# Sequence 0's keys and values from all experts, its first attention between the tiles, and w3's last chunk with full rows

## The chip, the cores and the metric

One core of one Trainium2 chip runs the whole program. The metric is the device time of one execution in microseconds (us); lower is better. Engines: PE (TensorE, matmuls; its weight loads are listed as PEld), DVE (VectorE), ACT (ScalarE), POOL (GpSimd) and SP (SyncE, which issues most DMAs).

## The reference

B = 16 sequences of 128 tokens, width 256, 16 heads of width 16. Two parts follow each other, each with a gated residual.

```python
# cross attention: every row of ctx goes through the weights of its own bucket (8 experts)
K_all = einsum('nd,edk->enk', kf, Wk_b);  V_all = einsum('nd,edk->enk', vf, Wv_b)
Kf = K_all[buckets, rows];  Vf = V_all[buckets, rows]
attend = (query_times[:, :, None] - key_times[:, None, :] < 0) | key_padding_mask
x = x + tanh(g_xattn) * (softmax(where(attend, Q K^T / sqrt(dk), NEG_INF)) V @ Wo + bo)   # Q from layernorm(x)

# feed-forward part: all 128 rows of a sequence, ordered by a router's score, in a causal attention,
# then rmsnorm and silu(h2 W1) * (h2 W2) W3, with DFF = 682
x = x + tanh(g_ffn) * ffn(layernorm(x))
```

## The kernel before

**Routing.** Each of the 2048 rows of `ctx` belongs to one of 8 experts. The rows are sorted by expert into NTILE = B + E - 1 = 23 tiles of 128 rows; a tile holds rows of one expert only. DVE turns the buckets into one-hot rows (L1082), PE counts with two matmuls (L755, L756), DVE works out each row's slot (L1090 to L1137), PE makes the table of which row stands at which place with 16 matmuls (L761), DVE sums it up (L1140), and POOL gathers the rows of each tile from DRAM with one indirect DMA per tile (L488).

**Tiles.** For each tile PE turns the rows (`turn_tile`, L768, two f32 transposes), ACT copies them (`copy_ctx`, L608), PE multiplies by the expert's weights (`project_tile`, L780, two f32 matmuls of 512 columns, each of which the trace shows as two records), ACT copies the result (L616), and SP stores it to `kv_sorted` in DRAM. The weights `wkv_sb`, 4 MB, come in one DMA (L390). SP waits for the gather of tile 4 (L396) before it issues the time rows, the padding rows and, between the stores, the other loads. When all tiles are stored, POOL can gather the keys and values of a sequence back (`gather_kv`, L501).

**Queries.** DVE makes all masks of the first attention (L1375, L1377), the statistics of all rows (L1383), and the normalised rows (L1394). PE turns them (`turn_xn`) and projects them (`queries`, L801), in four portions AHEAD: 0 to 6 behind the last tile, 7 to 9 in step -1, 10 and 11 in the middle of step 0 and 12 to 15 behind it. ACT copies both.

**Steps.** `pipeline` runs steps n = -1 to 18 on every engine, each with its own order written out by hand. Step n does the first attention of sequence n (`has.x`), the second of n - 1 (`has.y`), the feed-forward of n - 2 (`has.f`), stores n - 3 (`has.o`), and prepares the keys and scores of n + 1 (`has.next`). Steps 3 to 14 are a loop over two; step 16 is `last_y`, step 17 on PE `last_f`. Engines wait for each other by semaphores, so in steps -1 and 0, where only the x part exists, PE waits for the other engines in turn. The scores of a sequence are made twice: once with queries on the partitions, to find the maximum (`first_scores`, then DVE's reduction L1177 and `split_max`), once turned, from which the maximum is subtracted (`subtract_max`) before ACT's exponentials. `products` (L822) multiplies 32 rows at a time; `weigh_values` (L842) writes 32 columns at a time; POOL prepares operands for them (`split`, L523).

**w3.** `ff_down(i, m)` (L867) multiplies two of the six chunks of `hidden` by `w3_pad`. DFF = 682 is laid out over 6 x 128 = 768 rows, so that the last chunk (n = 5) has 64 rows, and `rows` takes only these. UP_HOME = (2, 0, 1), so that it is in `ff_down(0, ...)`, which stands just ahead of `first_scores` in a step. In steps 15 to 17 there are no first scores, and the calls of `ff_down` follow closer on each other.

Of the kernel before, what the change touches and what calls it, by code (L numbers as in the profile page):

```python
# [34 lines left out]
NTILE = B + E - 1  # L35
# [20 lines left out]
AHEAD = (range(0, 7), range(7, 10), range(10, 12), range(12, B))  # L56
TILE_BITS = P.bit_length() - 1

# [7 lines left out]
def pipeline(eng, step, last_y=None, last_f=None):  # L66

    for n in range(-1, FULL[0]):
        step(n, n % NS)
# [24 lines left out]
def build(nc, x, ctx_in, times, times_t, bucket_t, pad, pad_t, g_x, g_f, wq, wkv, wo, bo,  # L94
          w_router, wqkv_t, wout_t, g1, g2, w1t, w2t, w3t, out):
    stack = ExitStack()
    with stack:
# [146 lines left out]
        junk = late[:, 11 * D:12 * D]  # L244
        h2_t = late[:, 12 * D:13 * D].rearrange("p (k m) -> p k m", k=KC)
# [3 lines left out]
        tile_kv = [t[:, j * 2 * D:(j + 1) * 2 * D] for t in (flat_x, flat_y) for j in range(4)]  # L249
# [24 lines left out]
        rows_loaded = sem("rows_loaded")  # L274
        wq_loaded = sem("wq_loaded")
# [3 lines left out]
        wkv_loaded = sem("wkv_loaded")  # L279
# [108 lines left out]
        def _(sp):  # L388
            sp.dma_start(bucket_i[:, :], bucket_t).then_inc(bucket_loaded, 16)
            sp.dma_start(wkv_sb[:, :, :, :].rearrange("p a e n -> p (a e n)"), wkv).then_inc(wkv_loaded, 16)  # L390
# [6 lines left out]
            sp.dma_start(time_rows[:, :], times.rearrange("(a b) t -> a (b t)", a=1).to_broadcast([P, B * P])).then_inc(rows_loaded, 16)  # L397
            sp.dma_start(pad_rows[:, :], pad.rearrange("(a b) t -> a (b t)", a=1).to_broadcast([P, B * P])).then_inc(rows_loaded, 16)
            for i in range(NTILE):
                if i in (1, 3, 5, 7):  # L400
                    four = slice(2 * (i - 1), 2 * (i - 1) + 4)
                    sp.dma_start(x_all[:, four, :], x[four, :, :].rearrange("b p d -> p b d")).then_inc(x_loaded[i // 2], 16)
                if i == 9:
                    sp.dma_start(wq_sb[:, :, :], wq.rearrange("(k p) n -> p k n", p=P)).then_inc(wq_loaded, 16)
# [6 lines left out]
            sp.wait_ge(dve_const, 2)  # L411
            sp.dma_start(w1_pad[:, :, 0:DFF], w1t.rearrange("(k p) n -> p k n", p=P)).then_inc(ffw_loaded, 16)
# [5 lines left out]
            def step(n, p, full=False):  # L418
# [4 lines left out]
                if has.next:  # L423
                    if not full:
                        sp.wait_ge(qx_t_ready, n + 2 if n < 1 else B)
                    at_least(sp, turnedx_ready, n + 1)
                    sp.dma_start(qx_t[:, :, :], q_all[:, bass.ds(n + 1, 1), :, :].rearrange("p a k m -> p (a k) m")
                                 ).then_inc(qx_moved, 16)

            pipeline(sp, step)  # L430
# [6 lines left out]
        def _(pool):  # L437
            pool.memset(before_b[:, :], 1.0).then_inc(pool_const, 1)
# [16 lines left out]
                      allow_small_or_imprecise_dtypes=True).then_inc(routing_consts, 1)  # L455
            pool.memset(ident[:, :], 0.0).then_inc(pool_const, 1)
# [29 lines left out]
            for i in range(NTILE):  # L486
                at_least(pool, ctx_gathered[i % NG], 16 * (i // NG))
                pool.indirect_dma_start(out=tile_ctx[:, i, :], out_offset=None, in_=ctx_in,  # L488
                                        in_offset=bass.IndirectOffsetOnAxis(ap=tile_index[:, i:i + 1], axis=0)
                                        ).then_inc(ctx_gathered[i % NG], 16)  # L490

            def gather_kv(b):
# [5 lines left out]
                pool.wait_ge(kv_index_ready, b + 1)  # L498
                at_least(pool, pool_carried, b)
# [5 lines left out]
            def spread_v(b):  # L505
                pool.wait_ge(kv_gathered, 16 * b + 16)
# [21 lines left out]

            pool.wait_ge(powx_asked, 1)
            pool.tensor_tensor(powx_out[:, :], powx_in[:, :], half_row[:, :], ALU.pow).then_inc(powx_ready, 1)  # L530
            pool.wait_ge(bias_ready, 1)
            for b in range(B):
                pool.wait_ge(xn_ready, b + 1)
                pool.tensor_tensor(x_all[:, b, :], x_all[:, b, :], bias_row[:, :], ALU.add).then_inc(x_ready, 1)
# [908 lines left out]
```

## Time and profile before

| | |
|---|---|
| median of the runs | 466.11 us (465.8 to 466.46, 3 runs) |
| the profiled execution | 464.57 us, its span 462.7 us |
| granted TensorE clock, mean of the span | 1.000 |
| PE busy | 425.4 us, 92% of the span |
| DVE busy | 334.5 us, 72% |
| ACT busy | 277.2 us, 60% |
| POOL busy | 180.7 us, 39% |

The span runs from the first to the last instruction; the rest of an execution's time, 1.87 us here, lies around it. Times in views are from the span's start. In the page's picture of 40 slices of 11.6 us, PE shows 0 and 3 tenths in the first two and 9 tenths in most of the others. A row of a timeline that says x4 is four instructions merged; the value in brackets is the idle time of the engine ahead of them and what ended it. In the waits, the largest idle times of PE are single ones in the first 120 us.

### The profile page before, as it was taken

How to read it: one execution, taken by the hardware profiler on the slowest of the kernel's cores; microseconds unless marked ns; L12 is line 12 of the kernel's file. 1: busy time of each engine (PE TensorE's matmuls, PEld its weight loads, DVE VectorE, ACT ScalarE, POOL GpSimd, SP SyncE). 2: the span in 40 equal slices, each digit the busy share in tenths (PEclk: the TensorE clock that was granted, in tenths of full speed). 3: DMA queues.
4: the chain of work that ended last, by engine and by line, in shares of the span. 5: the costliest groups of instructions: out<-in, count | busy, mean ns of one | idle time of the engine just before them, and what ended most of it. 6: DMA issues, size and time to landing. Idle time of an engine off the chain costs nothing.

```text
span 462.7 us, 11713 instructions
## 1 busy us (share of the span) xinstructions
PE 425.4 (92%) x4128; PEld 319.0 (69%) x4128; DVE 334.5 (72%) x958; ACT 277.2 (60%) x588; POOL 180.7 (39%) x392
## 2 busy tenths in 40 slices
PE   0399998987799999999999999999999999999897
PEld 0144447764577878787777878777787787877676
DVE  6329770456778778797878787879797887878552
ACT  1044444545576767677676777676767676765231
POOL 5577663243534344342434343433343433320200
PEclk9999999999999999999999999999999999999999
DMA  8499956100001010101000000000010101000000
GB/s 310 128 282 382 329 179 212 35 19 18 24 13 36 14 40 8 45 0 45 20 25 23 23 23 23 23 23 23 23 34 11 34 11 45 0 13 1 12 1 24
DMA packets 16528, 29.31 MB, mean 63 GB/s; under 512 B 3054, under 2 KB 10392, under 8 KB 16248
## 3 DMA queue, kind: packets, MB, share of 16 engines
q1 hardware_dynamic: 12968, 21.51, 13.4%
q0 software_dynamic: 2384, 7.21, 5.4%
q10 hardware_dynamic: 1152, 0.28, 0.3%
q8 instruction: 15, 0.25, 0.2%
q14 instruction: 9, 0.07, 0.1%
HBM read 18.76 MB, written 8.13 MB: 58 GB/s over the span
## 4 chain that ended last, share of the span: by engine, by line
PE 84%; DVE 5%; DMA 3%; issue 3%; ACT 2%; POOL 2%; POOLq 0%; DVEq 0%
PE bank L863 18%; PE bank L822 14%; PE bank L872 11%; PE bank L780 9%; PE bank L801 7%; PE bank L842 7%; PE bank L850 6%; PE bank L969 3%; PE bank L814 3%; PE bank L768 2%; PE bank L835 2%; PE bank L808 2%; DMA kv_raw<-kv_sorted,kv_index 1%; PE bank L828 1%; ACT probsx L635 1%
## 5 line engine op out<-in xcount | busy, mean ns | idle before, releaser
L640 ACT ACTIVATE bank<-shut_now 128x512 f32<-128x512 bf16 x112 | 65.8, 600 | 55.1 <-DVE maxx_pad L1177 35.7
L863 PEld LDWEIGHTS bank<-tile_ctx,w_pad 128*128 128x128 f32 x704 | 82.2, 192 | 12.2 <-issue 7.2
L863 PE MATMUL bank<-tile_ctx,w_pad 128*128 128x128 f32 x704 | 89.4, 280 | 0.5 <-ACT tile_ctx L666 0.5
L1177 DVE TENSOR_REDUCE maxy_pad<-bank 128x4 f32<-128x512 f32 x64 | 39.8, 685 | 31.1 <-PE bank L822 31.1
L872 PE MATMUL bank<-w_pad,tile_ctx 128*128 128x256 f32 x192 | 55.0, 403 | 0.0
L1177 DVE TENSOR_REDUCE maxx_pad<-bank 128x4 f32<-128x512 f32 x64 | 40.9, 685 | 18.4 <-PE bank L822 18.4
L527 POOL TENSOR_TENSOR powy_out<-square,neg_half 128x2 f32<-128x2 f32 x16 | 11.5, 722 | 87.3 <-DVE square L1243 87.3
L780 PE MATMUL bank<-wkv_sb,tile_ctx_t 128*128 x92 | 44.6, 610 | 0.3 <-issue 0.3
L872 PEld LDWEIGHTS bank<-w_pad,tile_ctx 128*128 128x128 f32 x192 | 32.6, 188 | 15.9 <-issue 13.4
L640 ACT ACTIVATE bank<-shuty_t 128x512 f32<-128x512 bf16 x64 | 38.0, 598 | 1.0 <-DVE maxy_pad L1177 0.6
L635 ACT ACTIVATE probsy<-bank 128x512 f32<-128x512 f32 x64 | 33.0, 602 | 6.7 <-PE bank L835 6.6
L635 ACT ACTIVATE probsx<-bank 128x512 f32<-128x512 f32 x64 | 32.7, 594 | 4.5 <-PE bank L835 4.5
L517 POOL TENSOR_TENSOR split_held<-neg_half 1x1 f32<-1x1 f32 x64 | 14.7, 229 | 47.8 <-ACT kx_t L692 28.3
L801 PEld LDWEIGHTS bank<-h_t,wqkv_sb 128*128 128x128 f32 x256 | 31.0, 192 | 1.5 <-issue 0.7
L801 PE MATMUL bank<-h_t,wqkv_sb 128*128 128x128 f32 x256 | 31.2, 275 | 0.5 <-issue 0.5
L509 POOL TENSOR_TENSOR kv_held<-neg_half 1x1 f32<-1x1 f32 x16 | 2.9, 184 | 64.6 <-issue 58.7
L1191 DVE STREAM_TRANSPOSE mixed_blocks<-bank 128x512 f32<-128x512 f32 x32 | 22.6, 705 | 6.2 <-PE bank L842 6.2
L488 POOL DMA_INDIRECT tile_ctx<-in_ctx,tile_index x23 | 24.0, 1045 | 7.3 <-issue 6.7
L527 POOL TENSOR_TENSOR powh_out<-powh_in,neg_half 128x2 f32<-128x2 f32 x16 | 11.3, 709 | 39.3 <-DVE powh_in L1172 39.3
L1259 DVE SCALAR_TENSOR_TENSOR tile_ctx<-tile_ctx,bank 128x256 f32<-128x256 f32 x48 | 19.8, 413 | 8.6 <-ACT tile_ctx L648 8.5
L780 PEld LDWEIGHTS bank<-wkv_sb,tile_ctx_t 128*128 128x128 f32 x92 | 16.3, 196 | 12.7 <-issue 12.7
L648 ACT ACTIVATE tile_ctx<-bank 128x256 f32<-128x256 f32 x48 | 18.4, 382 | 5.6 <-PE bank L863 5.4
(199 smaller groups left out, 890.5 us busy)
## 6 DMA issues: line engine op xcount, KB each, us to landing
wkv_sb<-in_wkv SPq DMA_DIRECT2D x1, 4096.0 KB, 13.4
kv_sorted<-probsx SPq DMA_DIRECT2D x12, 256.0 KB, 7.7
kv_sorted<-probsy SPq DMA_DIRECT2D x11, 256.0 KB, 6.5
x_all<-in_x SPq DMA_DIRECT2D x4, 512.0 KB, 9.1
qx_t<-wkv_sb SPq DMA_DIRECT2D x16, 128.0 KB, 2.0
out<-tile_ctx SPq DMA_DIRECT2D x16, 128.0 KB, 1.7
time_rows<-in_times SPq DMA_DIRECT2D x1, 1024.0 KB, 5.7
wqkv_sb<-in_wqkv_t SPq DMA_DIRECT2D x1, 768.0 KB, 10.0
```

Source lines behind the costliest of these rows:

```text
L488: pool.indirect_dma_start(out=tile_ctx[:, i, :], out_offset=None, in_=ctx_in, in_offset=bass.IndirectOffsetOnAxis(ap=tile_index[:, i:i + 1 ...
L527: pool.tensor_tensor(dst[:, :], src, neg_half[:, :], ALU.pow).then_inc(done, 1)
L635: act.activation(probs[:, g, :, :], side[g][:, :].rearrange("p (c m) -> p c m", c=C), ACT.Exp, scale=SCALE).then_inc(done, 1)
L640: act.activation(bk[:, :].rearrange("p (c m) -> p c m", c=C), mask.unsqueeze(1).to_broadcast([P, C, P]), ACT.Copy, scale=NEG).then_inc(don ...
L780: ins = pe.matmul(banks[2 + i % 4][:, :], tile_ctx_t[i % 2][:, k, :], wkv_sb[:, k, bass.ds(expert, 1), :].rearrange("p a n -> p (a n)"), s ...
L801: ins = pe.matmul(dst[:, m * P:(m + 1) * P], w[:, k, m * P:(m + 1) * P], act_t[:, k, :], start=(k == 0 and m < clear), stop=(k == KC - 1), ...
L822: ins = pe.matmul(side[g][:, k * 2 * P:(k + 1) * 2 * P].rearrange("p (e m) -> p e m", e=2), a[rows, k, :], b[rows, k, :, :], start=False, ...
L842: ins = pe.matmul(bk[SLOT * g:SLOT * g + SLOT, c * P:(c + 1) * P], v[:, (H // KC) * (c // 2) + 2 * g + c % 2, :], probs[:, g, c, :], start ...
L850: ins = pe.matmul(dst, attn_t[:, k, :], w[:, k, :], start=(clear and k == 0), stop=(k == KC - 1), skip_group_check=True)
L863: ins = pe.matmul(bk[:, j * P:(j + 1) * P], w[:, k, c * P:(c + 1) * P], h2_t[:, k, :], start=(j + k == 0), stop=(k == KC - 1), skip_group_ ...
L872: ins = pe.matmul(sy[1][:, 0:D], hidden[rows, n * P:(n + 1) * P], w3_pad[rows, n, :], start=(i + j == 0), stop=(i == 2 and j == 1), skip_g ...
L1177: ins = dve.tensor_reduce(pad[:, :, g, 0], side[g][:, :].rearrange("p (c m) -> p c m", c=C), AX.X, ALU.max)
```

## The change

NTILE is 22 instead of 23, since sequence 0 no longer goes through the tiles. Its keys and values are computed at the start: for each expert POOL multiplies the turned context of sequence 0 with a mask that sets the rows of other experts to zero, and PE sums the products of all eight with the experts' weights in one PSUM bank (`first_experts`). The weights come in eight DMAs. The first attention of sequence 0, which was in steps -1 and 0, is spread between the tiles, at the places FIRST_X gives (after which tile which piece is done). The steps begin at n = 1. The queries of sequences 1 to 15 follow on the tiles in one row, with the turn of the keys of sequence 1 behind query 8. The gathers of tiles stand in four portions on POOL, with the pieces for sequence 0 between them. `ff_down` multiplies all 128 rows of each chunk; the rows beyond DFF in `hidden` are set to zero once. Tiles use other PSUM banks (one for the turns, two for the results) and other buffers ahead of their stores; SP loads the last weights only when all stores have landed.

```diff
-NTILE = B + E - 1
+NTILE = B + E - 2
-AHEAD = (range(0, 7), range(7, 10), range(10, 12), range(12, B))
+FIRST_X = {"k": 0, "xn": 3, "q": 4, "scores": 6, "max": 9, "turned": 10, "values": 12, "mix": 15, "h": 18}
+QUERIES_FIRST = 8
-    for n in range(-1, FULL[0]):
+    for n in range(1, FULL[0]):
...
+            sp.dma_start(first_bucket, bucket[0, :].rearrange("(a t) -> a t", a=1).to_broadcast([P, P])).then_inc(first_bucket_loaded, 16)
+            sp.dma_start(first_ctx_t.rearrange("p k m -> p (k m)"), ctx0_t).then_inc(first_ctx_loaded, 16)
+            for e in range(E):
+                sp.dma_start(wkv_sb[:, :, e, :], wkv.rearrange("p (k e n) -> p k e n", k=KC, e=E)[:, :, e, :]).then_inc(wkv_loaded[e], 16)
+            sp.dma_start(x_all[:, 0, :], x[0, :, :]).then_inc(first_x_loaded, 16)
...
             sp.wait_ge(dve_const, 2)
+            for j in range(NH):
+                sp.wait_ge(kv_stored[j], 16 * len(range(j, NTILE, NH)))
...
+            for e in range(E):
+                pool.tensor_scalar(first_ones[:, e, :], first_bucket, float(e), None, ALU.is_equal).then_inc(first_ones_ready, 1)
+                if e > 0:
+                    first_part(e - 1)
+            first_part(E - 1)
...
+            gather_tiles(range(0, 4))
+            pool.wait_ge(split_const, 1)
+            ahead(0)
+            gather_tiles(range(4, 6))
             pool.wait_ge(powx_asked, 1)
+            pool.tensor_tensor(powx_out[:, 0:1], powx_in[:, 0:1], half_row[:, 0:1], ALU.pow).then_inc(powx_ready, 1)
+            gather_tiles(range(6, 9))
+            split_q(0)
+            gather_tiles(range(9, NTILE))
...
+            def first_experts(first, last):
+
+                for e in range(first, last):
+                    pe.wait_ge(first_parts_ready, e + 1)
+                    pe.wait_ge(wkv_loaded[e], 16)
+                    for k in range(KC):
+                        ins = pe.matmul(sx[0][:, :], first_parts[:, e, k, :], wkv_sb[:, k, e, :], start=(e + k == 0),
+                                        stop=(e == E - 1 and k == KC - 1), skip_group_check=True)
+                if last == E:
+                    ins.then_inc(first_kv_in_psum, 1)
+
+            first_experts(0, 1)
             pe.wait_ge(routing_consts, 1)
             pe.wait_ge(onehot_ready, 1)
             pe.matmul(banks[6][:, 0:P], before_b[:, :], onehot_b[:, :, :], start=True, stop=True)
             pe.matmul(banks[7][:, 0:P], ones_b[:, :], onehot_b[:, :, :], start=True, stop=True).then_inc(counts_ready, 1)
+            first_experts(1, 5)
+
+            first_experts(5, E)
...
-                    rows = slice(0, P if n < FC - 1 else HALF)
-                    ins = pe.matmul(sy[1][:, 0:D], hidden[rows, n * P:(n + 1) * P], w3_pad[rows, n, :],
+                    ins = pe.matmul(sy[1][:, 0:D], hidden[:, n * P:(n + 1) * P], w3_pad[:, n, :],
...
+            turn_tile(0)
+            for i in range(NTILE):
+                if i + 1 < NTILE:
+                    pe.wait_ge(ctx_t_ready, i + 1)
+                    turn_tile(i + 1)
+                project_tile(i)
+                if i == FIRST_X["k"]:
+                    turn_k(0)
...
+            pe.wait_ge(kv_copied, NTILE)
+            turn_xn(1)
+            for b in range(1, B):
+                if b + 1 < B:
+                    turn_xn(b + 1)
+                project_q(b)
+                if b == QUERIES_FIRST:
+                    turn_k(1)
+            first_scores(0, False)
...
+            for b in range(1, 8):
+                masks(b)
...
+            dve.wait_ge(scoresx_ready, 1)
+            reduce_max(sx, maxx_pad, range(G), reducedx)
+            split_max(maxx_pad, maxx_terms, reducedx, G, maxx_ready)
+            for b in range(8, B):
+                masks(b)
+            dve.wait_ge(pvx_ready, 1)
+            divide(sx[0], attnx_t, attnx_ready, pvx_taken)
+            spreads(range(1, B), 2)
+            residual1(0, 0)
+            moments(x1[0][:, :])
+            normalise_x1(0, 0)
+            normalise(range(1, B), 2)
```

## Rows read from the trace of the kernel before

**Rows 1.** Page, part 4: shares of the span in the chain that ended last.

```profile
PE 84%; DVE 5%; DMA 3%; issue 3%; ACT 2%; POOL 2%; POOLq 0%; DVEq 0%
```

**Rows 2.** PE timeline, 0 to 62: start, us, line, operation, count, [idle before].

```profile
5.86 0.27 PE L755 MATMUL bank<-onehot_b,before_b 128*128 128x128 bf16 x1 [5.86 <-DVE onehot_b L1085]
...
19.51 0.66 PE L768 MATMUL bank<-ident,tile_ctx 128*128 128x128 f32 x2 [4.79 <-DMA tile_ctx<-in_ctx,tile_index]
...
21.33 3.36 PE L780 MATMUL bank<-wkv_sb,tile_ctx_t 128*128 x4 [0.27 <-issue]
24.52 0.38 PE L768 MATMUL bank<-ident,tile_ctx 128*128 128x128 f32 x2
24.74 1.88 PE L780 MATMUL bank<-wkv_sb,tile_ctx_t 128*128 x4
```

**Rows 3.** DVE timeline, 0 to 40: table of rows, first mask input.

```profile
14.76 0.20 DVE L1140 TENSOR_REDUCE table_cols<-bank 128x23 f32<-128x46 f32 x1 [0.43 <-PE bank L761]
...
31.36 1.23 DVE L1370 TENSOR_SCALAR open_rows<-pad_rows 128x2048 bf16<-128x2048 uint8 x1 [14.65 <-DMA pad_rows<-in_pad]
```

**Rows 4.** POOL timeline: first gather of a tile, adds of the bias.

```profile
15.95 1.23 POOL L488 DMA_INDIRECT tile_ctx<-in_ctx,tile_index  x1 [0.64 <-POOL tile_index L484]
...
53.80 12.03 POOL L534 TENSOR_TENSOR x_all<-x_all,bias_row 128x256 f32<-128x256 f32 x16 [0.80 <-DVE xn_all L1394]
```

**Rows 5.** DMA view: issues, size, us from issue to landing.

```profile
wkv_sb<-in_wkv SPq DMA_DIRECT2D x1, 4096.0 KB, 13.4
...
bucket_i<-in_bucket_t SPq DMA_DIRECT2D x1, 8.0 KB, 2.8
```

**Rows 6.** View of line 488, the gathers of tiles: their landings.

```profile
DMA to landing us min/median/max: 2.7/6.1/8.4
```

**Rows 7.** Timeline of SyncE's queue: the time rows.

```profile
24.01 0.34 SPq L397 DMA_DIRECT2D time_rows<-in_times  x1
```

**Rows 8.** PE timeline, 62 to 135: queries, first scores, longest idle.

```profile
67.97 0.63 PE L768 MATMUL bank<-ident,xn_all 128*128 128x128 f32 x4 [0.89 <-ACT probsy L616]
...
70.07 1.06 PE L801 MATMUL bank<-xn_t,wq_sb 128*128 128x128 f32 x8
...
75.63 1.06 PE L801 MATMUL bank<-xn_t,wq_sb 128*128 128x128 f32 x8
...
98.16 1.02 PE L814 MATMUL bank<-shutx,closed_b 128*128 128x512 bf16 x4 [1.05 <-DVE dve_held L1215]
...
113.66 1.10 PE L850 MATMUL bank<-wo_sb,attnx_t 128*128 128x256 f32 x4 [1.97 <-DVE attnx_t L1206]
```

**Rows 9.** Timeline of DVE: the first reduction of step 1.

```profile
100.33 2.48 DVE L1177 TENSOR_REDUCE maxx_pad<-bank 128x4 f32<-128x512 f32 x4 [0.42 <-PE bank L822]
```

**Rows 10.** Chain in time (start, us, what): gather of keys and values.

```profile
71.07 6.82 DMA kv_raw<-kv_sorted,kv_index
```

**Rows 11.** Chain from 184 to 212: end of a repeated step.

```profile
205.73 1.04 PE bank L842 x32
206.77 1.25 PE bank L872 x4
...
209.10 1.06 PE bank L872 x4
210.16 0.86 PE bank L850 x4
```

**Rows 12.** PE timeline, 405 to 463: w3 stages of steps 15 and 17.

```profile
426.12 2.39 PE L872 MATMUL bank<-w_pad,tile_ctx 128*128 128x256 f32 x8
428.35 1.03 PE L850 MATMUL bank<-wout_sb,attny_t 128*128 128x256 f32 x4
...
456.92 3.15 PE L872 MATMUL bank<-w_pad,tile_ctx 128*128 128x256 f32 x12
```

**Rows 13.** ACT and DVE timelines, 184 to 212: fills, then the reduction.

```profile
205.83 1.77 ACT L640 ACTIVATE bank<-shut_now 128x512 f32<-128x512 bf16 x3
...
209.17 1.89 DVE L1177 TENSOR_REDUCE maxx_pad<-bank 128x4 f32<-128x512 f32 x3 [0.23 <-PE bank L822]
```

More of the change, by code:

```diff
@@ new lines, in _ @@
+            pe.wait_ge(consts_ready, 1)
+            pe.wait_ge(experts_ready, 1)
+            pe.wait_ge(table_ready, 1)
+            turn_tile(0)
+            for i in range(NTILE):
+                if i + 1 < NTILE:
+                    pe.wait_ge(ctx_t_ready, i + 1)
+                    turn_tile(i + 1)
+                project_tile(i)
+                if i == FIRST_X["k"]:
+                    turn_k(0)
+                if i == FIRST_X["xn"]:
+                    turn_xn(0)
+                if i == FIRST_X["q"]:
+                    pe.wait_ge(wq_loaded, 16)
+                    project_q(0)
+                if i == FIRST_X["scores"]:
+                    pe.wait_ge(split_const, 1)
+                    pe.wait_ge(pads_ready, 6)
+                    first_scores(-1, False)
+                if i == FIRST_X["max"]:
+                    pe.wait_ge(maxx_ready, 1)
+                    turn_max(sy[3], maxx_terms).then_inc(maxx_in_psum, 1)
+                if i == FIRST_X["turned"]:
+                    first_turned(0)
+                if i == FIRST_X["values"]:
+                    pe.wait_ge(probsx_ready, G)
+                    pe.wait_ge(vx_ready, 1)
+                    weigh_values(sx[0], vx, probsx).then_inc(pvx_ready, 1)
+                if i == FIRST_X["mix"]:
+                    pe.wait_ge(wo_loaded, 32)
+                    mix_heads(sx[3][:, D:2 * D], attnx_t, wo_sb, attnx_ready, 0, True).then_inc(mixx_ready, 1)
+                if i == FIRST_X["h"]:
+                    pe.wait_ge(h_ready, 1)
+                    turn(sy[3], h).then_inc(h_in_psum, 1)
@@ L1398, in _ @@
             prepare(wqkv_sb, g1_col, 1, 3 * D).then_inc(qkv_ready, 1)
-            dve.wait_ge(consts_ready, 1)
-            dve.wait_ge(pads_ready, 6)
+            dve.wait_ge(ctx_turned, NTILE)
+            dve.memset(hidden[HALF:P, WHOLE:DFFP], 0.0)
+            for k in range(KC):
+                dve.wait_ge(ffw_loaded, 16 * 5)
+                prepare(w1_pad, g2_col, k, DFFP)
+                ins = prepare(w2_pad, g2_col, k, WHOLE)
+            ins.then_inc(ffw_ready, 1)
             pipeline(dve, step, last_y)
-_ORDER = ["x", "ctx", "times", "times_t", "bucket_t", "pad", "pad_t", "g_x", "g_f", "wq", "wkv", "wo", "bo",
+_ORDER = ["x", "ctx", "ctx0_t", "times", "times_t", "bucket", "bucket_t", "pad", "pad_t", "g_x", "g_f", "wq", "wkv", "wo", "bo",
           "w_router", "wqkv_t", "wout_t", "g1", "g2", "w1t", "w2t", "w3t"]
```

336 lines of the change are left out of this document (195 added, 141 removed).

## The prediction

> **What bounds the kernel now.** I read the chain first: PE holds 84% of the span [rows 1]. Then the timeline of PE, which falls in three stretches. The lead, 0 to 19.5 us: PE is nearly empty, while the routing of rows to experts runs on DVE, the table of rows is made (at 14.76) and the first gather of a tile is made on POOL (at 15.95) and lands [rows 2 to 4]. The head, 19.5 to 100.3: 23 tiles of keys and values, one every 1.94 us once PE is at its upper clock, then sixteen queries mixed with the steps -1 and 0, with the stalls of a start in them [rows 2, 8]. From 100.33, where DVE takes up the scores of sequence 1, to the end: steps 1 to 17, where PE's chain is nearly unbroken; the reader should see in the chain of a repeated step that one PE group follows on another [rows 9, 11]. So two things decide: when the work reaches the point of 100.33, and how long PE takes per step behind it. What leads from that point on (DVE's reduction, the turned maxima, the score, the masks) is the same in both kernels, so the head's shift goes through one to one.
>
> **The lead.** The change puts the sum over experts for sequence 0 there: eight experts of two f32 matmuls of 512 columns, the same shape as a tile's, so 1.72 us each at the upper clock (a tile is 1.94, less 0.22 for its turn [rows 2]): 13.8 us on PE, in a stretch where PE was idle. But the table of rows now stands behind all eight on PE's queue, and the two counting matmuls, on which routing hangs, behind the first. Start: its weights are the fourth transfer on SP's queue, issued at about 0.81 + 3 x 0.4 = 2.0 (an issue costs 0.34 to 0.4 [rows 7]); a small transfer lands in 2.8, and 4 MB took 13.4, so an eighth adds (13.4 - 2.8)/8 = 1.3 [rows 5]: 6.1. POOL makes the inputs: it waits for the sequence's context (about 4.7), then two comparisons (0.3 each, an estimate) and a product, bounded by its 128x256 add of 0.75 [rows 4]: 6.1 too. Later inputs come every 1.05, later weights every 1.3, both faster than 1.72, so PE bounds from here. Clock: the first tile's records stand 0.85 us apart at first and its four fill 3.19 (21.33 to 24.52), the next tile's only 1.72: PE was at 1.2 GHz until about 24.1 and at 2.4 behind it, 2.8 us after its matmuls began to follow closely [rows 2]. (The granted clock reads 1.00 in every stretch of the profile; the spacing of the records does not agree.) The expert phase meets the same: a loss of 1.4 to 3, I take 2. Its end: 6.2 + 13.8 + 2.0 + 0.4 for counts = 22.4. DVE's routing starts with the counts at 9.7 instead of 5.86 [rows 2] and needs under 8.9 us to the table [rows 3], so it is done by 18.6 and hidden. The table's fifteen matmuls, DVE's reduction and its hand-overs: 1.3, so the table is ready at 23.7 instead of 14.96; from there to the first turn of a tile it took 19.51 - 14.96 = 4.55 [rows 2, 3]. **The first tile is turned at 28.2 instead of 19.5: +8.7.** Bounds +7.7 (early clock) to +10 (weights or inputs a microsecond late).
>
> **The head.** From the first turn on, in the new order, by PE's time:
> - Tile 0: 5.0 as before (19.51 to 24.52) if PE starts at 1.2 GHz. At 2.4 GHz its matmuls take 1.72 instead of 3.19 and the two turns some 0.4 less: 3.1.
> - Tiles 1 to 20 at 1.94, the last without a turn 1.72: 40.5. (NTILE is 22: one tile less, -1.94.)
> - Between them: four turns of 0.22, a query of 0.9, the first scores of 2.0 (98.16 to 100.33 less the hand-over [rows 8, 9]), the turned scores 2.3 (the same masks and products, plus the maxima), the values 1.0, the mix 0.9 [rows 11]: 8.0.
> - Stalls of POOL's queue. The gather of tile 4 stands behind the split of the first keys, and this behind the projection of tile 0, the copy on ACT and the turn of keys. Split done 2.1 after projection 0, gather issued at +2.4, landed 3.1 later (2.7 is the least [rows 6]): +5.5, while PE wants tile 4 at +4.2: 1.3 of waiting. When tile 4 lands, SP at last issues the time and pad rows (before at 24.01 [rows 7]) and all pent-up stores, and gathers issued then take 6 to 8 [rows 6]: tile 6 some 0.7 late. Tile 9, behind the split of the first queries, I get on time by under 1. Together 2.0, bounds 0 to 5.
> - The masks need the pad rows, which land 7.35 after their issue (24.01 to 31.36 [rows 3, 7]); then DVE's conversion, seven pairs of masks and the reduction of 2.5 [rows 9], some 8 us. I get the maxima some 3 us before PE's turn of them: hidden. The division, the mix and the normalised rows of sequence 0 fall between tiles 12 and 18 with 1 to 3 us to spare: nothing.
> - Queries 1 to 15: 0.9 to start, 2.1 for the first turns and query (67.97 to 70.07), thirteen at 1.11 (5.56 for five, 70.07 to 75.63) and 0.9 for the last [rows 8]: 18.3. The gather of keys and values of sequence 1 can't start before the last tile is stored: 4.0 from the last projection (67.08) to its issue (71.07), and 6.8 to its landing, with the last weights loading beside it [rows 8, 10]. PE has eight queries ahead of it, 10.6 with their start, against 10.8: 0.2 of waiting, and 0.3 for the turn. Without that cover it would cost up to 10.8.
> - Scores of sequence 1, to DVE: 2.2 [rows 8, 9].
>
> Sum from the first turn: 5.0 + 40.5 + 8.0 + 2.0 + 18.3 + 0.5 + 2.2 = 76.5 from a low clock, 74.6 from a high one; it was 100.33 - 19.51 = 80.8. With the lead: 28.2 + 76.5 = 104.7 (+4.4), or 102.8 (+2.5).
>
> Which clock? The lead now ends with 16 us of dense work, then PE idles for the table, POOL and the gather, 4.5 us. The rows show PE keeping the upper clock over 1.97 us of idling [rows 8]; no row shows 4.5 us after dense work. I take the upper as slightly likelier and the other as a rival.
>
> **Full rows.** In `ff_down` one chunk of six had 64 rows, the rest 128. The first pair (128, then 64) takes 1.25 us, the second pair (128 twice), also between products of 32 rows and other work, 1.06, and the mix, of equal size with no change of rows beside it, 0.86 [rows 11]: each change of the row count costs about 0.1, and a pair of 64 rows brings extra ones. With full rows the first pair too should take 1.06: 0.19 less in steps 2 to 14, 2.5 us. In step 15 eight records take 2.23 (426.12 to 428.35) against 2 x 0.86 + 0.1 = 1.83; in steps 16 and 17 twelve take 3.0, of which 3 x 0.86 are needed [rows 12]: 1.2 in all. **-3.7**, bounds -2.5 to -4.7. Cover is there, though thin: ACT's fills end at 207.60 and the products would start at 207.83 instead of 208.02; DVE waits 0.23 for the scores [rows 13], so a gain of 0.19 passes and a larger one wouldn't.
>
> The Trainium skill ("TensorE: Matmul & The Clock Gate", section on LDWEIGHTS) says the time of a weight load goes with its columns and not its rows. By that alone a 64-row chunk costs what a full one does and this term would be 0 (rival D); the two pairs in the rows differ by 0.19.
>
> Edits at nothing: the zeroing of 64 rows of `hidden`, the preparation of the last weights (now ahead of the steps on DVE, done by about 99 where its next scores come at 103), `qx_t` moved on SP behind the weight loads (needed 10 us later), first bucket and rows on SP's idle queue. If DVE's preparation were late, it would add up to 2.
>
> **Sum.** +2.5 - 3.7 = -1.2 on the profiled execution's 464.57 (its span is 462.7). The median shown is 466.11, 1.5 above it; the same difference there gives 464.9.
>
> **Rivals.**
> A. *PE starts the tiles at 1.2 GHz.* Then +4.4 - 3.7 = +0.7: 466.8. For it: 4.5 us of idling is over twice what the rows cover, and tile 0 did start low before. Against it: what preceded then was 2 us of scattered small matmuls. The Trainium skill (same page, "What's actually happening") says that the clock is gated down again after PE has been idle; that is this case.
> B. *POOL's queue becomes the bound of the tiles* (the slower side). Gathers now wait behind splits that wait for ACT and PE. It decides from the point where a gather is issued less than its own landing time ahead of PE: I have 5.5 against 4.2 at tile 4 and about even at tiles 6 and 9. If landings are nearer 8 than 6, tiles 6 to 10 cost 3 to 4 more: 468.5.
> C. *The lead is shorter.* Clock up after 2.7 us, gathers at 2.7 without the big load beside them, no stall at 6: -0.7 - 0.4 - 1.3: 462.5.
> D. *Full rows give nothing*: the 0.19 that the first pair has more is of its place, behind products of 32 columns, and not of its rows: 464.9 + 3.7 = 468.6. Against it: steps 15 to 17 show the excess too, with other neighbours.
>
> **How the numbers follow.** Forecast 0.42, A 0.27, B 0.14, C 0.13, D 0.04. Each carries about 1.5 us of its own; a change under 0.2% (0.93 us) is about what a measurement of this kernel can't tell from none. The forecast gives faster in 6 of 10, same in 3; A half same, a third slower; C faster; B and D slower. Faster 0.44, same 0.27, slower 0.29. The range takes in A, and C and B to their middle: 461.8 to 468.5; the forecast's own is 463.4 to 466.4.
>
> **What the new profile would show.** First turn of a tile near 28.2, with PE busy from about 6 to 22.5 and the first records 0.85 apart; tile 0 in 3.1 or 5.0 (forecast or A); PE idle ahead of tile 4 by 1.3 and at most 1 at 6 and 9 (more is B); first reduction of sequence 1 on DVE near 102.8; 1.06 for both pairs of `ff_down`, and each repeated step shorter by 0.19. What would make it wrong: experts that don't keep PE busy (weights in eight pieces slower than one), DVE's routing longer than 8.9 beside POOL's products, or a step in which ACT's fills take up the 0.19.

## The result, and the profile after

The changed kernel takes 476.67 us (median of 4, 473.81 to 476.85), the kernel before, run beside it, 465.96 (median of 4): ratio 1.019, interval 1.015 to 1.023. Forecast was 464.9 with a range up to 468.5: wrong, and on the wrong side. The profiled execution took 476.65, its span is 474.9. Set against the 463.4 that the forecast gives for a profiled execution (464.57 - 1.2), 13.3 us are to be found; in the medians it is 11.8 (476.67 against 464.9). Medians take in all executions, while the ratios and their intervals leave out slow ones, those over 1.5% above the fastest of their kernel.

The page of the changed kernel, parts 2 and 4 (the slices are 11.9 us each; compare [rows 1]):

```profile
PE   2959899998789999999999999999999999999896
...
PEclk9979999999879999999999999999999999999999
...
PE 75%; issue 6%; DVE 5%; DMA 5%; ACT 4%; POOL 4%; SPq 0%; POOLq 0%
```

PE is busy earlier than before, but its share of the chain fell from 84% to 75%. The clock row, all 9 in the kernel before, falls twice: in the third slice, at the first tiles, and in the eleventh and twelfth (119 to 142 us), long behind what was moved. To find these places I read PE's timeline (columns as in [rows 2], lines moved by the edit: 780 is now 890, 768 is 878, 850 is 948, 822 is 920):

```profile
8.42 3.78 PE L855 MATMUL bank<-wkv_sb,tile_ctx 128*128 128x512 f32 x4 [8.42 <-POOL tile_ctx L467]
...
12.20 13.00 PE L855 MATMUL bank<-wkv_sb,tile_ctx 128*128 128x512 f32 x28
25.04 0.54 PE L871 MATMUL bank<-probsy,probsx 128*128 128x44 bf16 x15
30.01 0.41 PE L878 MATMUL bank<-ident,tile_ctx 128*128 128x128 f32 x2 [4.43 <-DMA tile_ctx<-in_ctx,tile_index]
...
32.20 3.77 PE L890 MATMUL bank<-wkv_sb,tile_ctx_t 128*128 x4 [0.33 <-issue]
...
38.84 0.38 PE L878 MATMUL bank<-ident,tile_ctx 128*128 128x128 f32 x2
...
41.22 0.41 PE L878 MATMUL bank<-ident,tile_ctx 128*128 128x128 f32 x2 [0.28 <-DMA tile_ctx<-in_ctx,tile_index]
42.09 1.98 PE L890 MATMUL bank<-wkv_sb,tile_ctx_t 128*128 x4 [0.46 <-ACT tile_ctx_t L685]
...
48.99 0.41 PE L878 MATMUL bank<-ident,tile_ctx 128*128 128x128 f32 x2 [1.87 <-DMA tile_ctx<-in_ctx,tile_index]
49.86 1.98 PE L890 MATMUL bank<-wkv_sb,tile_ctx_t 128*128 x4 [0.46 <-ACT tile_ctx_t L685]
...
78.69 1.13 PE L948 MATMUL bank<-wo_sb,attnx_t 128*128 128x256 f32 x4 [0.90 <-DMA wout_sb<-in_wout_t]
...
125.11 1.10 PE L948 MATMUL bank<-wo_sb,attnx_t 128*128 128x256 f32 x4 [2.43 <-DVE attnx_t L1338]
```

and the windows (start:end, length, busy time of PE, PEld, DVE, ACT, POOL with counts, PE's granted clock, DMA share, GB/s):

```profile
25.00:30.00 5.00, 0.57 (x16) 0.45 (x15) 3.12 (x24) 0.60 (x1) 2.80 (x4) 1.00 0.10 31
30.00:38.00 8.00, 6.87 (x15) 3.35 (x16) 0.00 (x0) 2.00 (x5) 3.06 (x7) 0.57 0.20 48
38.00:48.00 10.00, 8.38 (x31) 4.19 (x29) 0.57 (x2) 3.98 (x9) 5.99 (x9) 1.00 0.68 175
122.00:126.40 4.40, 1.97 (x17) 1.36 (x15) 3.45 (x12) 2.05 (x5) 1.18 (x4) 1.00 0.00 0
126.40:137.00 10.60, 9.10 (x76) 4.97 (x76) 4.99 (x17) 2.94 (x6) 3.85 (x8) 0.52 0.10 26
```

The first tile is turned at 30.01 (forecast 28.2). From 30 to 38 the granted clock is 0.57 in the mean, near the lower level (1.2 GHz); tile 0's four matmuls take 3.77 instead of some 1.9. Behind it PE waits at tile 4 (41.22), at tile 6 (48.99) and at the mix (78.69). Step 1, which both kernels have, waits 2.43 for the turned values (125.11; it was 1.97 [rows 8]), and then the clock is 0.52 in the mean for 10.6 us. DVE's timeline gives the point up to which the head counts:

```profile
112.25 2.49 DVE L1309 TENSOR_REDUCE maxx_pad<-bank 128x4 f32<-128x512 f32 x4 [5.45 <-PE bank L920]
```

112.25 instead of 100.33 [rows 9]; forecast 102.8. From there to the end of the span it is 362.65, before 362.4: what the full rows save is gone too. What goes is in step 1, as the turned maxima of step 2 show, before (L828) and after (L926):

```profile
125.16 0.40 PE L828 MATMUL bank<-ident_b,maxx_pad 128*128 128x128 bf16 x4 [0.73 <-DVE maxx_pad L1183]
```

```profile
140.38 0.40 PE L926 MATMUL bank<-ident_b,maxx_pad 128*128 128x128 bf16 x4 [0.77 <-DVE maxx_pad L1315]
```

From the first reduction to there it was 24.83, and is 28.13. POOL's and SP's timelines tell why the lead and tiles 4 and 6 were late:

```profile
6.61 1.06 POOL L491 TENSOR_SCALAR tile_ctx<-tile_ctx 128x128 f32<-128x128 int32 x2 [4.11 <-DMA tile_ctx<-in_ctx_t]
7.65 0.71 POOL L467 TENSOR_TENSOR tile_ctx<-tile_ctx 128x256 f32<-128x256 f32 x1
...
36.96 0.18 POOL L562 TENSOR_TENSOR split_held<-neg_half 1x1 f32<-1x1 f32 x1 [4.61 <-ACT kx_t L699]
37.13 0.95 POOL L568 TENSOR_SCALAR kx_split<-kx_t,parity 128x256 f32<-128x256 f32 x2
38.24 1.06 POOL L530 DMA_INDIRECT tile_ctx<-in_ctx,tile_index  x1 [0.16 <-issue]
...
41.35 1.02 POOL L530 DMA_INDIRECT tile_ctx<-in_ctx,tile_index  x1 [0.18 <-issue]
```

```profile
1.72 0.43 SPq L406 DMA_DIRECT2D tile_ctx<-in_ctx_t  x1
2.19 6.23 SPq L408 DMA_DIRECT2D wkv_sb<-in_wkv  x8
...
41.10 0.34 SPq L419 DMA_DIRECT2D time_rows<-in_times  x1
```

POOL stands 4.61 us before the split of the first keys, and all gathers from tile 4 on are behind it. The full rows themselves work as intended; the chain of a repeated step (start, us, what; compare [rows 11]):

```profile
220.13 1.04 PE bank L940 x32
221.16 1.06 PE bank L969 x4
222.23 1.08 PE bank L920 x16
223.30 1.06 PE bank L969 x4
```

The first pair of `ff_down` takes 1.06 like the second, where it took 1.25.

The change has one more edit, which the section on it leaves out, in every step: PE subtracts the maxima of the first attention (`subtract_max`) before it adds the second attention's masks, where this stood between the first and the second of them. So in step 1 the values of the first attention are ready 12.86 us after the reduction and not 13.33 (125.11 less 112.25, and 113.66 less 100.33 [rows 8, 9]), and PE, which has less left to do by then, waits longer for them. No run changes this edit alone.

My theory before the experiments: the head loses by waits that the new order of two queues makes (the table behind the experts on PE, gathers behind the split on POOL), and by PE's lower clock behind the idle 4.43 us and the waits of some 2 us; the full rows gain. The rival theory: the moved attention of sequence 0 costs what it costs, and step 1 is longer because something of it now lies elsewhere.

### The profile page after: what moved, and what is told of

It is laid out like the page before. It is cut to its first block, busy times and chain, and to the rows that moved or that the text cites. A ratio compares the mean times of both kernels' runs of the same rounds, so it can differ in the third digit from the quotient of the medians.

```text
span 474.9 us, 11783 instructions
## 1 busy us (share of the span) xinstructions
PE 438.3 (92%) x4153; PEld 328.1 (69%) x4153; DVE 331.5 (70%) x964; ACT 277.3 (58%) x587; POOL 189.5 (40%) x404
## 4 chain that ended last, share of the span: by engine, by line
PE 75%; issue 6%; DVE 5%; DMA 5%; ACT 4%; POOL 4%; SPq 0%; POOLq 0%
PE bank L961 17%; PE bank L920 11%; PE bank L969 9%; PE bank L899 7%; PE bank L940 6%; PE bank L948 6%; PE bank L890 6%; PE bank L855 3%; PE bank L1111 3%; ACT bank L708 3%; PE bank L878 2%; DMA tile_ctx<-in_ctx,tile_index 2%; DMA kv_raw<-kv_sorted,kv_index 1%; PE bank L926 1%; POOL tile_ctx L530 1%
## 5 line engine op out<-in xcount | busy, mean ns | idle before, releaser
L969 PE MATMUL bank<-w_pad,tile_ctx 128*128 128x256 f32 x192 | 51.3, 394 | 0.0
L1309 DVE TENSOR_REDUCE maxx_pad<-bank 128x4 f32<-128x512 f32 x64 | 41.0, 685 | 10.6 <-PE bank L920 9.7
L969 PEld LDWEIGHTS bank<-w_pad,tile_ctx 128*128 128x128 f32 x192 | 34.2, 189 | 10.6 <-issue 7.1
L855 PE MATMUL bank<-wkv_sb,tile_ctx 128*128 128x512 f32 x32 | 16.8, 683 | 8.4 <-POOL tile_ctx L467 8.4
L920 PE MATMUL bank<-ky_split,qk_t 32*128 32x256 f32 x256 | 18.3, 400 | 4.4 <-ACT bank L708 3.4
## 6 DMA issues: line engine op xcount, KB each, us to landing
x_all<-in_x SPq DMA_DIRECT2D x3, 512.0 KB, 10.6
```

The source lines that it names most:

```text
L855: ins = pe.matmul(sx[0][:, :], first_parts[:, e, k, :], wkv_sb[:, k, e, :], start=(e + k == 0), stop=(e == E - 1 and k == KC - 1), skip_gr ...
L920: ins = pe.matmul(side[g][:, k * 2 * P:(k + 1) * 2 * P].rearrange("p (e m) -> p e m", e=2), a[rows, k, :], b[rows, k, :, :], start=False, ...
L969: ins = pe.matmul(sy[1][:, 0:D], hidden[:, n * P:(n + 1) * P], w3_pad[:, n, :], start=(i + j == 0), stop=(i == 2 and j == 1), skip_group_c ...
L1309: ins = dve.tensor_reduce(pad[:, :, g, 0], side[g][:, :].rearrange("p (c m) -> p c m", c=C), AX.X, ALU.max)
```

## The experiments

The edits to `after` are told against the changed kernel. "Reduction" is the start of DVE's first reduction of step 1, "stretch" the time from there to the end of the span; both, and the first turn of a tile, are of the profiled execution. The kernel before, run beside them, had medians of 465.96 to 468.99, with executions from 462.3 to 471.0.

| kernel | median us | ratio to before, interval | first turn | reduction | stretch |
|---|---|---|---|---|---|
| before | 465.96 | 1 | 19.51 | 100.33 | 362.4 |
| after | 476.67 | 1.019, 1.015 to 1.023 | 30.01 | 112.25 | 362.65 |
| e1 full rows alone | 463.51 | 0.994, 0.991 to 0.997 | 20.08 | 100.86 | 359.7 |
| e2 all but full rows | 479.50 | 1.030, 1.024 to 1.036 | 29.05 | 112.82 | 363.2 |
| e3 table early | 472.45 | 1.013, 1.008 to 1.019 | 26.57 | 108.88 | 362.0 |
| e4 gathers first | 472.75 | 1.015, 1.009 to 1.021 | 29.72 | 108.70 | 362.5 |
| e5 filler at one wait of step 1 | 473.97 | 1.016, 1.010 to 1.022 | 30.02 | 111.75 | 360.45 |
| e6 filler in the lead | 473.18 | 1.012, 1.006 to 1.018 | 29.77 | 111.39 | 360.3 |
| e7 table early, gathers first, zeros later | 466.56 | 0.999, 0.996 to 1.002 | 24.64 | 103.06 | 360.4 |
| e8 e7 and fillers | 464.06 | 0.994, 0.991 to 0.996 | 25.16 | 103.64 | 358.9 |
| e9 filler at both waits of step 1 | 473.48 | 1.012, 1.006 to 1.019 | 29.04 | 112.37 | 358.7 |
| e10 e4 and all fillers | 467.18 | 1.001, 0.997 to 1.005 | 29.55 | 106.29 | 358.7 |
| e11 e8, keys of sequence 1 later | 461.66 | 0.986, 0.982 to 0.991 | 25.78 | 101.19 | 358.8 |
| e12 e1 again, beside e11 | 463.73 | 0.994, 0.990 to 0.998 | 20.25 | 101.87 | 362.9 |

**The two halves of the change.** e1 makes the full rows in the kernel before; e2 takes them out of the changed kernel.

```diff
-                    rows = slice(0, P if n < FC - 1 else HALF)
-                    ins = pe.matmul(sy[1][:, 0:D], hidden[rows, n * P:(n + 1) * P], w3_pad[rows, n, :],
+                    ins = pe.matmul(sy[1][:, 0:D], hidden[:, n * P:(n + 1) * P], w3_pad[:, n, :],
...
+            dve.memset(hidden[HALF:P, WHOLE:DFFP], 0.0)
```

> The kernel before with the full rows in ff_down and nothing else of the change. My theory: behind the first reduction of step 1 the changed kernel took as long as the one before (362.7 against 362.4 us), because a stretch at a low clock in step 1 cost 3.3 us and the full rows gave 3.0 back. Then the full rows alone give 2.5 to 3.7 us: ratio 0.992 to 0.995, the first pair of ff_down 1.06 us instead of 1.25. Rival (the weight load goes by columns, not rows): no change, ratio 1.000.

> The changed kernel with 64 rows in the last chunk again. Theory: the two parts are independent, so it is 2.5 to 3.7 us slower than the changed kernel (476.7), about 480, first reduction of step 1 near 112.2 as there. Rival: the full rows have to do with the fall of the clock in step 1 (PE is only a little less busy with them); then the clock stays up in step 1 here and the time is about 476.

The chain of e1, and its PE timeline at step 15 (compare [rows 11, 12]):

```profile
205.90 1.04 PE bank L842 x32
206.94 1.06 PE bank L871 x4
208.00 1.08 PE bank L822 x16
```

```profile
424.81 1.99 PE L871 MATMUL bank<-w_pad,tile_ctx 128*128 128x256 f32 x8
426.88 1.13 PE L850 MATMUL bank<-wout_sb,attny_t 128*128 128x256 f32 x4
...
445.65 2.75 PE L871 MATMUL bank<-w_pad,tile_ctx 128*128 128x256 f32 x12
```

In place, the first pair takes 1.06; the neighbour in front, products of 32 columns, is the same as in [rows 11], so it was the rows (rival D is out). Alone the full rows give 2.6 us: the stretch is 359.7 against 362.4. That is less than 3.7: thirteen repeated steps are shorter by 1.84 together (0.14 each and not 0.19: in every other step the products behind the pair start 0.02 late and take 1.15 instead of 1.08), and in step 15 the eight matmuls take 1.99 instead of 2.39, but the mix behind them waits for its own inputs (DVE makes them from 426.51 on), so that 0.05 of the 0.4 arrives; the twelve of steps 16 and 17 take 2.75 instead of 3.15 each, 0.8. So the change's loss is all of the other half: e2 is 2.8 above the changed kernel in the median. By the profiles it is 1.1 (477.79 against 476.65), since e2 lost less to the clock in step 1: its low stretch began at 131, not 126. From the turned maxima of step 2 to the end, behind all this, e2 takes 337.2, the changed kernel 334.5: 2.7 for the full rows, as in e1. That pointed to the clock as a cost of its own.

**The queue of PE.** e3 puts the counting matmuls first and the table behind the third expert.

```diff
-            first_experts(0, 1)
             pe.wait_ge(routing_consts, 1)
...
-            first_experts(1, 5)
-            first_experts(5, E)
+            first_experts(0, 3)
...
             ins.then_inc(table_in_psum, 1)
+            first_experts(3, E)
```

> The changed kernel with PE's order of the lead altered: counts ahead of the experts, the table behind expert 2, experts 3 to 7 behind it. Theory: the table stood behind all experts, which held up the first gather, and the idling of 4.4 us behind it let the clock fall. Then the table is summed up near 17 instead of 25.6, the first turn of a tile comes near 26 instead of 30.0 (POOL reaches the gathers only at 22), PE idles under 2 us ahead of it, tile 0 takes about 3 us instead of 5.8, and the whole is 6 to 8 us faster than the changed kernel: about 469.5. Rival: the lead is bound by POOL and the loads of weights, and the clock falls all the same: 2 us faster at most.

```profile
15.75 0.54 PE L868 MATMUL bank<-probsy,probsx 128*128 128x44 bf16 x15
...
26.57 0.41 PE L876 MATMUL bank<-ident,tile_ctx 128*128 128x128 f32 x2 [1.62 <-DMA tile_ctx<-in_ctx,tile_index]
...
45.00 0.41 PE L876 MATMUL bank<-ident,tile_ctx 128*128 128x128 f32 x2 [2.07 <-DMA tile_ctx<-in_ctx,tile_index]
```

```profile
26.50:32.00 5.50, 3.98 (x10) 1.85 (x11) 0.00 (x0) 0.94 (x3) 2.11 (x4) 0.79 0.31 73
...
45.00:50.00 5.00, 4.53 (x10) 2.09 (x11) 4.00 (x15) 1.25 (x3) 3.92 (x5) 0.68 1.07 391
```

The table is made at 15.75 and not at 25.04, the idle time ahead of the first tile falls from 4.43 to 1.62, and the first turn comes 3.4 earlier. 4.2 us of the time went, less than the 6 to 8 that I had expected, while the clock still fell behind waits of 1.62, 0.84 and 0.60, and a second time behind the wait of 2.07 at tile 6.

**The queue of POOL.** e4 issues eight gathers before the first split.

```diff
-            gather_tiles(range(0, 4))
+            gather_tiles(range(0, 8))
             pool.wait_ge(split_const, 1)
             ahead(0)
-            gather_tiles(range(4, 6))
             pool.wait_ge(powx_asked, 1)
...
-            gather_tiles(range(6, 9))
+            gather_tiles(range(8, 9))
             split_q(0)
```

> The changed kernel with eight gathers of tiles on POOL's queue ahead of the first split of keys, instead of four, so that none of tiles 4 to 7 waits for ACT and PE. Theory: POOL's order is what makes PE wait ahead of tiles 4 and 6 (3.8 us in all): these waits go, tile phase 3 to 4 us shorter, about 473. Rival: the gathers are late because of the loads that SP issues when tile 4 lands; then a wait of the same size moves to tile 6 or 8 and the time is 476.

```profile
40.53 0.38 PE L877 MATMUL bank<-ident,tile_ctx 128*128 128x128 f32 x2
...
45.52 0.38 PE L877 MATMUL bank<-ident,tile_ctx 128*128 128x128 f32 x2
```

Tiles 4 and 6 start without a wait, and 3.9 us are saved in the median, 3.6 of them before the first reduction (0.3 of these by an earlier first turn). This is rival B's mechanism, alone.

**The clock.** e5 puts ten extra matmuls of 512 columns, whose result nobody reads, ahead of the mix of step 1, where PE had waited 2.43; e9 adds five more at the second wait of that step, ahead of the turn of `h`. e6 puts twenty in the lead behind the table and five around the first turns.

```diff
+                if has.n == 1:
+                    for _ in range(10):
+                        add_mask(sx[1], shutx_t[:, 0, :])
                 if has.x:
```

> The changed kernel with ten extra mask matmuls (0.215 us each, into a bank that is free then) in step 1, ahead of the mix of heads, where PE otherwise idles for 2.43 us. Theory: the clock falls at 126 because PE had idled in that stretch, and this cost 3 us (from the first reduction to the end 362.7 us, 359.7 in the kernel with full rows alone). With the extra work the clock reads 1.00 there and that stretch is 359.5 to 360: about 473.5. Rival: the fall comes at that place for another reason; then the time stays 476.5.

> The changed kernel with 20 extra bf16 matmuls of 512 columns (4.3 us) behind the table, and five more around the first two turns, so that PE is busy until the first tile lands. Theory: my rival A was right, the idle 4.4 us let the clock fall; busy, it stays up, the first turns to the third tile take 5.3 to 6 us instead of 8.8, the whole is 3 to 3.6 us faster: about 473. Rival: the stretch is slow because of the gathers and not of the clock; then no change.

> The changed kernel with extra mask matmuls in step 1 at both places where PE idled: ten ahead of the mix, five ahead of the turn of h. With the ten alone the low clock shrank from 9.5 us to about 3 and began at 130, behind the second of these places. Theory: it is PE's idling that lets the clock fall; now it reads 1.00 from 112 to 145, and the stretch from the first reduction to the end takes 359.7 to 360.2 us (362.7 in the changed kernel). Rival: the fall only moves on again, and the stretch stays at 360.5 or above.

PE's timeline of e6 at the turn of tile 3, then windows of e6:

```profile
36.09 0.38 PE L878 MATMUL bank<-ident,tile_ctx 128*128 128x128 f32 x2
```

```profile
30.00:38.00 8.00, 7.56 (x27) 3.36 (x25) 0.00 (x0) 2.79 (x7) 4.31 (x9) 1.00 0.18 48
...
47.00:51.00 4.00, 3.33 (x6) 1.58 (x7) 3.96 (x13) 0.38 (x1) 3.23 (x4) 0.58 1.07 392
```

Windows of e9, and its turned maxima of step 2:

```profile
122.00:126.40 4.40, 4.14 (x23) 2.39 (x21) 3.46 (x12) 2.16 (x5) 1.29 (x4) 1.00 0.00 0
126.40:137.00 10.60, 9.33 (x107) 6.19 (x104) 8.36 (x25) 5.64 (x11) 4.41 (x9) 1.00 0.09 26
```

```profile
136.72 0.40 PE L926 MATMUL bank<-ident_b,maxx_pad 128*128 128x128 bf16 x4 [0.73 <-DVE maxx_pad L1321]
```

e9 is the clean one. With both waits filled the granted clock is 1.00 (2.4 GHz) in the 10.6 us where it was 0.52, and the stretch is 358.7 instead of 362.65: 4.0 us from matmuls that only keep PE busy. From the reduction to the turned maxima of step 2 it takes 24.35, less than the 24.83 of the kernel before. With one wait filled (e5) the clock fell later, behind the second wait (0.84 over the window), and 2.2 came back; in e8 and e11, below, with the same one wait filled, it stayed at 1.00. So nothing in step 1 is longer by its work; the rival theory falls there.

In the lead e6 kept the clock at 1.00 and the turn of tile 3 came at 36.09 and not 38.84, 6.3 us behind the first turn and not 8.8, as the theory says (it gave 5.3 to 6). But the reduction moved by only 0.9: PE, now earlier, met the late gathers sooner (it waited 1.20 at tile 4, where it had waited 0.28, and 1.63 at tile 6), and behind the second wait the clock was 0.58. A hole that is left takes back what is won ahead of it. Of the 3.5 us in the median the larger part is in the stretch, 360.3 against 362.65, where e6 changes nothing: there its clock fell less.

**Is the fall in step 1 the change's doing?** e12 is e1 again.

> The kernel before with full rows alone, again, beside the one above. Theory: as before, ratio 0.992 to 0.997 (about 463.5), and the mended version is at most 2 us faster than this. Rival: the mended version is clearly faster, by more than 3 us, so the move of sequence 0 pays once its waits are gone.

Windows of e12, then of e1:

```profile
115.00:125.00 10.00, 8.06 (x70) 4.71 (x71) 5.29 (x20) 2.94 (x6) 3.85 (x8) 0.68 0.10 28
```

```profile
115.00:125.00 10.00, 8.23 (x100) 5.71 (x98) 7.82 (x22) 4.68 (x9) 3.86 (x8) 1.00 0.11 29
```

The same kernel shows 0.68 in one execution and 1.00 in another, with the same wait of 1.97 in front; the stretch is 362.9 and 359.7. So the fall also comes in the old step 1, for 3.2 us, in some executions and not in others. Nor was the kernel before free of it: of its 70 executions beside the experiments 8 show a mean granted clock of 1.000 (462.3 to 465.4 us) and the others 0.985 to 0.996, though no trace of them shows where it fell; the profiled one was one of the few. In the changed kernel's order the fall in step 1 came in all six profiles without fillers there (after and e2, e3, e4, e6 and e7; e7 is described below), and its four executions show 0.982 to 0.985. Why one execution keeps the clock over 1.97 us and another does not, these runs don't show.

**Mending it all.** e7 is e3 and e4 together, with POOL's six zero and one fills moved behind the first four gathers. e8 adds fillers around the first turns and at the first wait of step 1, and the mix of sequence 0 stands behind tile 16 instead of 15. e10 leaves the table where the change has it, and takes e4, all fillers and the mix behind tile 16. e11 is e8 with ten instead of eight queries ahead of the keys of sequence 1, and POOL's power of the first rows ahead of the first split.

```diff
-QUERIES_FIRST = 8
+QUERIES_FIRST = 10
...
-            ahead(0)
             pool.wait_ge(powx_asked, 1)
             pool.tensor_tensor(powx_out[:, 0:1], powx_in[:, 0:1], half_row[:, 0:1], ALU.pow).then_inc(powx_ready, 1)
+            ahead(0)
```

> The changed kernel with the table behind expert 2 and eight gathers ahead of the first split, and on POOL the clearing of vx, vy and the maxima behind the first four gathers instead of ahead of them. Theory: the first turn of a tile comes near 25, right behind expert 7, so that PE doesn't idle and the clock stays up; the waits at tiles 4 and 6 are gone. First reduction of step 1 near 101 to 102 (before 100.3, changed 112.3); with the fall of the clock in step 1 still there the whole is near 466, without it near 463. Rival: the savings of the two single runs (4.2 and 3.9) just add, the clock falls as there: 468.5.

> The last one with the extra matmuls around the first turns and in step 1, and the first mix behind tile 16 instead of 15. Theory: no stretch at a low clock and no wait for the output weights; first reduction near 100.5, behind it 359.7: about 461 to 463, no better than the full rows alone (463.5) by more than 2 us. Rival: other waits of the head show up and it stays above 465.

> The changed kernel with PE's order of the lead left as it is (the table behind all experts), but with eight gathers ahead of the first split, the extra matmuls of the lead and of step 1, and the mix behind tile 16. Theory: the three causes add. Of the 12 us by which the changed kernel's head is late, waits at the tiles (4 to 5) and the low clock at the start (3.5) go, the late table stays: first turn of a tile near 29.7, first reduction of step 1 near 104.5 to 105.5, behind it 359.7, together 466 to 467. That is my forecast's head for the case of a high clock, 2 us late for the lead. Rival: some of it is counted twice, and the first reduction comes at 107 or later.

> The version with everything mended (table behind expert 2, eight gathers first, extra matmuls, mix behind tile 16), and two waits that its trace still shows taken away: the keys of sequence 1 turned behind query 10 instead of 8 (PE waited 1.5 us for their gather) and POOL's power for sequence 0 ahead of the split of its keys (PE waited 0.8 and then 0.9 us around it). Theory: first reduction of step 1 near 100.8 to 101.5 instead of 103.6, the whole 461 to 462. Rival: the waits only move (the split of the keys, now later, becomes what the scores wait for), and it stays at 464.

PE's timeline of e11:

```profile
16.73 0.54 PE L867 MATMUL bank<-probsy,probsx 128*128 128x44 bf16 x15
...
25.78 0.38 PE L875 MATMUL bank<-ident,tile_ctx 128*128 128x128 f32 x2
...
27.87 1.98 PE L887 MATMUL bank<-wkv_sb,tile_ctx_t 128*128 x4
```

e7's reduction, at 103.06, missed the expected 101 to 102, and e8 missed on both counts: 103.64 for 100.5, and 464.06 for at most 463. The fillers around the first turns had nothing to win there, as e7's clock was 1.00 at the first tiles without them.

e10 tells how the 9.9 us between it and the changed kernel's profile (466.75 against 476.65) divide: 6.0 before the first reduction (gathers, clock at the tiles, and the later mix), 4.0 behind it (clock in step 1). It still misses the expected reduction by 0.8, as PE waited 1.56 at 96.28 for the gathered keys and values of sequence 1, which are issued only when the last tile is stored and had too few queries before them. e8 waited 1.51 there, and e11 put two more queries ahead.

e11 is the best version, 461.66 against 463.73 for the full rows alone beside it; but their intervals against the kernel before overlap, the lowest executions of both are 461.01, and e1, the kernel of e12, had one at 459.60. By their profiles, e11 reaches the first reduction 0.3 later than e1 (101.19 against 100.86) and is 0.9 shorter behind it, as e9 was 1.0 shorter there. So the moved attention, mended, gains nothing in the head that these runs can tell. Most of e11's lead seems to be that its clock didn't fall: its six executions show a mean granted clock of 0.996 to 1.000, the twelve of e12 0.985 to 0.996.

## Why the prediction was wrong, point by point

The 13.3 us, by the prediction's own steps:

- **"The first tile is turned at 28.2".** It was 30.01, 1.8 late. The start failed: the experts began at 8.42 instead of 6.2. The context of the sequence landed only at 6.6 (issued at 1.72; assumed 4.7), while the eight weight pieces were issued right behind it for 6.23 us; and a comparison on POOL takes 0.53, not 0.3, its product 0.71 (0.75 assumed). No run changes the start alone. The terms behind held: 16.6 for experts and counts against 16.2, the low clock at their start included; from the table to the first turn 5.0 against 5.8.
- **"Which clock? I take the upper as slightly likelier."** PE idled 4.43 us, much as forecast, and the tiles began at the lower clock: rival A came. It was also mis-sized: I gave 1.9 for tile 0 alone, but the clock rose only during tile 1, 8.83 from the first turn to the turn of tile 3 instead of the forecast's 5.3 (3.1 + 1.94 + 0.22): 3.6. Of these 2.8 are the clock, since e7, at 1.00 and without fillers, took 6.05 (24.64 to 30.69). The other 0.8 is the 3.1 for tile 0, too little at the upper clock: e7 took 3.90, with waits of 0.74 and 0.52 between the first turns and matmuls. The Trainium skill ("TensorE: Matmul & The Clock Gate", "What's actually happening") has the clock gated down again after idling; the window at 30, behind 4.43 us of idling, agrees, and at 126 it fell behind a wait of 2.43. My evidence for a clock that is kept over 1.97 us [rows 8] was one execution; e12 shows the other outcome.
- **"Together 2.0, bounds 0 to 5" for stalls of POOL's queue.** 5.9: tile 4 1.1 (forecast 1.3), tile 6 2.7 (0.7), the mix 1.1 for the output weights, which I had with time to spare, and small waits of 1.1. 3.9 too little, 0.9 above the bound. The split was done at 38.1, and the low clock is part of the reason, since it delayed the keys that the split waits for: in e6, at 1.00, their turn came at 33.93 and not 35.76, and tile 4 at 39.54 and not 41.22. So the two rivals that I priced apart, A and B, are one chain.
- **The rest of the head** held: query phase 20.0 from the first turn of a query to the reduction (20.1 in my terms, its wait for the keys of sequence 1 0.17 against 0.2). 1.8 + 3.6 + 3.9 = 9.3 of the 9.45 by which the reduction missed 102.8.
- **"What leads from that point on is the same in both kernels, so the head's shift goes through one to one."** The work is the same but for the moved `subtract_max`, which gains rather than loses (24.35 in e9 against 24.83 before); the clock was not the same: 28.1 us from the first reduction to the turned maxima of step 2 against 24.8 before, 3.3. This step wasn't in the sum, a rival or a bound, although the row of 1.97 us of idling stood in my evidence. It fails for step 1; from there to the end e2, with 64 rows in the last chunk as before, takes 337.2 and the kernel before 337.5.
- **Full rows, -3.7.** -2.6 (e1), at the weak end of the bounds: the price of the first pair (1.25 against 1.06) was right, but only 0.14 of its 0.19 arrived per step, and in step 15 the cover that I checked in the repeated step alone ended first. The Trainium skill ("TensorEngine Tiling (Array Packing)", "Key Properties") says that a change of tiling mode drains TensorE; the pair with and without the 64-row chunk, 1.25 and 1.06, agrees, if such a chunk counts as a change of mode, which no trace here shows. By my rule for rival D (time of a weight load by its columns alone) nothing would have been gained; e1 speaks against it.

Behind the reduction that is 3.3 and 1.1, less 0.4: 362.65 against my 358.7, 3.95. Of the 0.4, 0.3 is what e2 is shorter than the kernel before behind step 1; which edit gives it no run shows. With 9.45 before it: 13.4.

Of the rivals, A and B both came, at larger sizes, and with them a third thing that I hadn't seen. Priced as one chain with the prediction's own sizes (466.8 for A, and 3.5 for B) they give 470.3; the rest is their larger sizes, the late start, the smaller gain of the full rows and step 1.

## What to carry to other kernels

Work moved into an idle stretch of an engine is free only if nothing small and critical stands behind it on that engine's queue: here the table stood behind eight experts on PE, and gathers behind a split on POOL, each for some 4 us; ask of every moved instruction what it now stands before. A wait on TensorE costs more than its length where the granted clock falls behind it (here 3 to 4 us more for waits of some 2), so give a new wait at the start a second term for the clock, and look at the granted clock of more than one execution before taking "it kept its clock" as a fact. When one delay feeds another's input, price them together and not as rivals.

## What the runs showed of the hardware

- In step 1, where waits of some 2 us lie between stretches of scattered work, the clock fell: after a wait of 2.43 it was 0.52 in the mean for 10.6 us; extra matmuls in the two waits of that step kept it at 1.00 and gave 4.0 us (e9). The same wait of 1.97 in one kernel brought the lower clock in one execution and not in another (0.68 and 1.00).
- When it falls differs. In the changed kernel it was still 1.00 from 122 to 126.4, and the mix behind the wait took 1.10; from 126.4 on it was 0.52. In e12 the mix itself, right behind the wait of 1.97, took 1.95.
- Leaving out half the rows of a chunk made it dearer: the pair of chunks with 128 and 64 rows (256 columns each) took 1.25, the pair with 128 rows throughout 1.06.
- Eight issues of 512 KB pieces took SP 6.23 us, 0.78 each, against 0.43 for the small transfer ahead of them and 0.42 for the one issue of all 4 MB in the kernel before.
